# A graph layer on one core: a third gathered tile of every second block is fetched by single-row loads

### Which function is being tuned?

```python
# x: 6250 x 256, edge_attr: 206250 x 128, dst is sorted; all f32
h = relu(layernorm(x))
node_t = h @ W_node + b_node              # 6250 x 256
edge_t = edge_attr @ W_edge + b_edge      # 206250 x 256
messages = node_t[src] * edge_t
aggregated = segment_sum(messages, dst, num_segments=6250)
return x + aggregated @ W_out + b_out
```

### Which lines change?

In blocks 2, 4, ..., 24 tile 1 is no longer gathered by GpSimd. Its 128 rows go into a buffer of their own by single-row loads during the two blocks before: 40 on SyncE and 24 on ScalarE in each. Every block's list grows from 128 to 168 rows on SyncE and to 152 on ScalarE (without the third rows in the last). `SP_TURNS` and `ACT_TURNS` say how many rows of the pair and of the third tile follow each edge load and each seed. The batches of register reads are now 24 on both. The first message of such a block is multiplied in two halves, the second after a wait for the third tile's rows.

```diff
+SP_TURNS = [(21, 0)] * 2 + [(11, 10)] * 4 + [(21, 0)] * 2
+ACT_TURNS = [(4, 0)] * 2 + [(4, 1)] * 24 + [(4, 0)] * 6
+def fetch_order(turns):
+    pair, third, order = 0, TE, []
+    for n, m in turns:
+        order += [*range(pair, pair + n), *range(third, third + m)]
+        pair, third = pair + n, third + m
+    return order
-    SPLOAD, ACTLOAD = 32, 16
+    SPLOAD, ACTLOAD = 24, 16
+    SP3, ACT3 = 40, 24
+    SPN, ACTN = P + SP3, P + ACT3
+        third_rows = x_ring[:, 0, 2, :]
...
@@ SyncE
-            def fetch_rows(z, first, rows=16):
-                for n in range(first, first + rows):
+            def fetch_rows(z, turn, third):
+                first = sum(n + m for n, m in SP_TURNS[:turn])
+                for n in range(first, first + sum(SP_TURNS[turn])):
                     if n % SPLOAD == 0:
...
+                    q = sp_list[n]
+                    if q < P:
+                        sp.dma_start(row_pair[z][q:q + 1, 0, :].bitcast(U8), row_in_table(held[0][n % SPLOAD])
+                                     ).then_inc(sp_landed[z], 16)
+                    elif third:
+                        q += (0 if z else 64) - P
+                        sp.dma_start(third_rows[q:q + 1, :].bitcast(U8), row_in_table(held[0][n % SPLOAD])
+                                     ).then_inc(sp_third, 16)
...
+                        if (c, s) == (1, 0) and z == 0 and not (static and b == 0):
+                            sp.wait_ge(msg_ready, 32 * b + 1)
+                            sp.sem_inc(third_free, 1)
-                        fetch_rows(1 - z, 32 * c + 16 * s)
+                        fetch_rows(1 - z, 2 * c + s, not (static and b == NBLK - 1))
@@ GpSimd
+                    if third and j == 1:
+                        continue
...
+            with pool.Fori(1, NBLK // 2) as q:
+                gather_block(2 * q, True)
+                gather_block(2 * q + 1, False)
+            gather_block(NBLK - 1, True)
@@ ScalarE
+                    elif third:
+                        q += SP3 + (0 if z else 64) - P
+                        act.dma_start(third_rows[q:q + 1, :].bitcast(U8), row_in_table(held[0][n % ACTLOAD])
+                                      ).then_inc(act_third, 16)
...
-                        fetch_rows(1 - z, 32 * c + 4 * j)
+                        fetch_rows(1 - z, 8 * c + j, not (isinstance(b, int) and b == NBLK - 1))
@@ VectorE
+                if (c, u, r) == (0, 0, 0) and third_turn is not None:
+                    nc.vector.tensor_tensor(msg[:, q, 0, :], ps_E[q][:, 0, :], gathered[:, s, 2 * q, :], ALU.mult)
+                    dve.wait_ge(sp_third, 32 * SP3 * third_turn)
+                    dve.wait_ge(act_third, 32 * ACT3 * third_turn)
+                    nc.vector.tensor_tensor(msg[:, q, 1, :], ps_E[q][:, 1, :], third_rows, ALU.mult).then_inc(msg_ready, 1)
+                else:
+                    nc.vector.tensor_tensor(msg[:, q, :, :], ps_E[q][:], rows, ALU.mult).then_inc(msg_ready, 1)
```

More of the change, by code:

```diff
@@ L63, in gnn_program @@
         table_bytes = node_table.bitcast(U8).rearrange("n d -> (n d)")
-        row_at = nc.dram_tensor("row_at", (NBLK + 2, 2 * P), I32, kind="Internal").ap()
+        row_at = nc.dram_tensor("row_at", (NBLK + 2, SPN + ACTN), I32, kind="Internal").ap()
         x_ring = sb("x_ring", [P, 4, 4, D])
@@ L81, in gnn_program @@
         row_pair = [x_ring[:, 1, 1:3, :], pair_rows[:]]
-        row_calc = pair_rows[0:NBLK + 2, 0, :].bitcast(I32)
-        sp_idx = x_ring[0:1, 2, 2, :].bitcast(I32).rearrange("a (z p) -> a z p", z=2)
-        act_idx = x_ring[0:1, 1, 3, :].bitcast(I32).rearrange("a (z p) -> a z p", z=2)
+        third_rows = x_ring[:, 0, 2, :]
+        row_calc = pair_rows[0:NBLK + 2, :, :].rearrange("p t d -> p (t d)").bitcast(I32)[:, 0:SPN + ACTN]
+        sp_idx = [x_ring[0:1, 2, 2 + z, :].bitcast(I32)[:, 0:SPN] for z in range(2)]
+        act_idx = [x_ring[0:1, 1 - z, 3, :].bitcast(I32)[:, 0:ACTN] for z in range(2)]
         src_all = sb("src_all", [P, 64 * (NBLK + 1)], I32)
@@ L204, in gnn_program @@
         act_idx_seen = sem("act_idx_seen")
+        sp_third = sem("sp_third")
+        act_third = sem("act_third")
+        third_free = sem("third_free")
         raw_stats = sem("raw_stats")
@@ L307, in load_sp_indices @@
             def load_sp_indices(b, z):
-                sp.dma_start(sp_idx[:, z, :], row_at[bass.ds(b, 1), 0:P]).then_inc(sp_idx_loaded[z], 16)
+                sp.dma_start(sp_idx[z], row_at[bass.ds(b, 1), 0:SPN]).then_inc(sp_idx_loaded[z], 16)
             held = [None]
-            def fetch_rows(z, first, rows=16):
-                for n in range(first, first + rows):
+            sp_list = fetch_order(SP_TURNS)
+            def fetch_rows(z, turn, third):
+                first = sum(n + m for n, m in SP_TURNS[:turn])
+                for n in range(first, first + sum(SP_TURNS[turn])):
                     if n % SPLOAD == 0:
                         held[0] = nc.values_load_multi_w_load_instructions(
-                            sp_idx[0:1, z, n:n + SPLOAD], engines=[nc.sync.engine], min_val=0, max_val=(N - 1) * ROW,
+                            sp_idx[z][0:1, n:n + SPLOAD], engines=[nc.sync.engine], min_val=0, max_val=(N - 1) * ROW,
                             skip_runtime_bounds_check_because="src holds row numbers of x")[1]
-                    sp.dma_start(row_pair[z][n:n + 1, 0, :].bitcast(U8), row_in_table(held[0][n % SPLOAD])
-                                 ).then_inc(sp_landed[z], 16)
+                    q = sp_list[n]
[6 more added lines that the diff above has]
+                                     ).then_inc(sp_third, 16)
             def edge_block(b, z, turns):
@@ L384, in _, with gather @@
                 pool.wait_ge(node_stored[z], 16 * stores_in(z))
-            def gather(b, c, s, tiles=TPG):
+            def gather(b, c, s, tiles=TPG, third=False):
                 i = 4 * b + c
@@ L396, in gather, with gather_block @@
                                             ).then_inc(rows_landed[s][j // 4], 16)
-            def gather_block(b):
+            def gather_block(b, third):
                 for c in range(4):
@@ L401, in gather_block @@
                     few = c == 1 and not (isinstance(b, int) and b == 0) or c == 3 and isinstance(b, int) and b < MORE
-                    gather(b, c, 0, 6 if few else 8)
+                    gather(b, c, 0, 6 if few else 8, c == 0 and third)
                     gather(b, c, 1, 6 if c == 3 else 8)
[L404 to L407, removed]
+            gather_block(0, False)
+            gather_block(1, False)
+            with pool.Fori(1, NBLK // 2) as q:
+                gather_block(2 * q, True)
+                gather_block(2 * q + 1, False)
+            gather_block(NBLK - 1, True)
             pool.wait_ge(idx_staged, IT)
@@ L507, in load_act_indices, with fetch_rows @@
             def load_act_indices(b, z):
-                act.dma_start(act_idx[:, z, :], row_at[bass.ds(b, 1), P:2 * P]).then_inc(act_idx_loaded[z], 16)
+                act.dma_start(act_idx[z], row_at[bass.ds(b, 1), SPN:SPN + ACTN]).then_inc(act_idx_loaded[z], 16)
             held = [None]
-            def fetch_rows(z, first, rows=4):
-                for n in range(first, first + rows):
+            act_list = fetch_order(ACT_TURNS)
+            def fetch_rows(z, turn, third):
+                first = sum(n + m for n, m in ACT_TURNS[:turn])
+                for n in range(first, first + sum(ACT_TURNS[turn])):
                     if n % ACTLOAD == 0:
                         held[0] = nc.values_load_multi_w_load_instructions(
[L516 to L519, removed]
+                            act_idx[z][0:1, n:min(n + ACTLOAD, ACTN)], engines=[nc.scalar.engine], min_val=0,
+                            max_val=(N - 1) * ROW, skip_runtime_bounds_check_because="src holds row numbers of x")[1]
+                    q = act_list[n]
+                    if q < P:
+                        act.dma_start(row_pair[z][q:q + 1, 1, :].bitcast(U8), row_in_table(held[0][n % ACTLOAD])
+                                      ).then_inc(act_landed[z], 16)
+                    elif third:
+                        q += SP3 + (0 if z else 64) - P
+                        act.dma_start(third_rows[q:q + 1, :].bitcast(U8), row_in_table(held[0][n % ACTLOAD])
+                                      ).then_inc(act_third, 16)
             def seed_block(b, z, turns):
@@ L699, in one_hot, with landed @@
                                         ALU.is_equal).then_inc(sel_ready, 1)
-            def landed(b, c, s, h):
+            def landed(b, c, s, h, first_quads):
                 if h == 0:
-                    return 64 * (4 * b + c + 1)
+                    return first_quads + 64 * c + 64 if s == 0 else 64 * (4 * b + c + 1)
                 if s == 1:
@@ L710, in landed, with multiply @@
                 return 224 * b + (32 if c == 0 else 64 * c)
-            def multiply(b, c, u, r, turn):
```

(33 more changed lines are left out.)

### What does the profiler show before the change?

One profiled execution on the slowest core, in us unless ns is written; L12 is line 12 of the kernel. 1 busy time (PEld: TensorE's weight loads), 2 busy tenths in 40 slices (PEclk: granted clock), 3 DMA queues, 4 the chain that ended last, 5 costly groups with the idle time before them and its releaser, 6 DMA issues.

```text
span 1982.4 us, 49112 instructions
## 1 busy us (share of the span) xinstructions
PE 1728.0 (87%) x10495; PEld 1537.3 (78%) x10495; DVE 951.7 (48%) x2123; ACT 588.3 (30%) x1035; POOL 1486.1 (75%) x1571
## 2 busy tenths in 40 slices
PE   8779888888888888898888998988988888988887
PEld 6668877788777787787787887887877777877876
DVE  6455444445444445444444444444444444544444
ACT  6523223233233232232232232232222222232231
POOL 7677777777777777777777777777777777777775
PEclk9899999999999999998999998998998998998999
DMA  9755555555555655555556555555555555555554
GB/s 304 253 154 174 167 166 180 174 161 179 177 163 172 184 163 172 183 163 174 173 162 183 172 166 173 177 165 173 177 169 172 164 182 171 163 179 166 172 176 137
DMA packets 138496, 348.71 MB, mean 176 GB/s; under 512 B 36454, under 2 KB 57528, under 8 KB 138232
## 3 DMA queue, kind: packets, MB, share of 16 engines
q0 software_dynamic: 74976, 204.83, 35.5%
q1 hardware_dynamic: 50278, 132.01, 20.5%
q10 hardware_dynamic: 12978, 9.60, 1.6%
HBM read 333.45 MB, written 12.85 MB: 175 GB/s over the span
## 4 chain that ended last, share of the span: by engine, by line
POOL 25%; issue 25%; PE 18%; DMA 13%; ACTq 8%; DVE 7%; DVEq 2%; ACT 2%; POOLq 0%
POOL gathered L393 25%; DMA gathered<-node_table,src_stage 12%; PE ps_A L979 9%; PE ps_E L965 7%; ACTq L518 6%; DVE msg L733 4%; PE ps_E L939 1%; ACT ps_E L478 1%; DVEq L737 1%; ACTq L515 1%; DMA x_ring<-in_x 1%; PE ps_E L929 0%; ACT aT_sb L500 0%; DVE aggT L742 0%; DVE raw_stat L751 0%
## 5 line engine op out<-in xcount | busy, mean ns | idle before, releaser
L393 POOL DMA_INDIRECT gathered<-node_table,src_stage x1504 | 1429.2, 950 | 463.3 <-issue 422.0
L979 PEld LDWEIGHTS ps_A<-sel,msg 128*128 128x128 f32 x6440 | 881.0, 202 | 329.8 <-DVE msg L733 184.7
L979 PE MATMUL ps_A<-sel,msg 128*128 128x80 f32 x6440 | 884.2, 283 | 216.0 <-DVE msg L733 214.9
L965 PE MATMUL ps_E<-we_sb,e_sb 128*128 128x256 f32 x3224 | 909.9, 407 | 21.4 <-ACT ps_E L478 19.2
L478 ACT COPY ps_E<-bias 128x512 f32<-128x512 f32 x802 | 473.0, 590 | 1239.3 <-DVE msg L733 902.8
L733 DVE TENSOR_TENSOR msg<-ps_E,gathered 128x512 f32<-128x512 f32 x752 | 516.5, 687 | 512.3 <-DMA gathered<-node_table,src_stage 470.7
L965 PEld LDWEIGHTS ps_E<-we_sb,e_sb 128*128 128x128 f32 x3224 | 585.4, 201 | 77.1 <-ACT ps_E L478 22.6
L742 DVE TENSOR_TENSOR aggT<-aggT,ps_A 128x160 f32 x403 | 129.8, 322 | 349.2 <-PE ps_A L979 275.1
L696 DVE TENSOR_TENSOR sel<-ps_I,rel 128x320 f32<-128x320 f32 x403 | 194.5, 483 | 54.1 <-issue 46.7
L380 POOL DMA_INDIRECT raw<-in_x,src_early x50 | 47.6, 952 | 15.1 <-issue 15.1
L746 DVE COPY src_stage<-src_all 128x16 int32 (+1 forms) x100 | 18.7, 187 | 76.6 <-ACT aT_sb L500 76.6
(11 more groups left out here) (82 smaller groups left out, 284.6 us busy)
## 6 DMA issues: line engine op xcount, KB each, us to landing
e_sb<-in_edge SPq DMA_DIRECT2D x202, 512.0 KB
pair_rows<-node_table SPq DMA_DIRECT2D x1664, 1.0 KB
pair_rows<-node_table ACTq DMA_DIRECT2D x1664, 1.0 KB
x_ring<-node_table SPq DMA_DIRECT2D x1536, 1.0 KB
x_ring<-node_table ACTq DMA_DIRECT2D x1536, 1.0 KB
gathered<-node_table,src_stage POOLq DMA_INDIRECT x1508, 3.7
x_ring<-in_x SPq DMA_DIRECT2D x12, 512.0 KB, 6.4
node_table<-msg SPq DMA_DIRECT2D x24, 256.0 KB, 5.2
```

The costliest lines, as they stand in the source:

```text
L393: pool.indirect_dma_start(out=gathered[:, s, j, :], out_offset=None, in_=node_table, in_offset=bass.IndirectOffsetOnAxis(ap=src_stage[:, c ...
L965: last = nc.tensor.matmul(ps_E[j % 4][0:TE, t, :], e_sb[:, (j // 4) % 2, c * TE:(c + 1) * TE], we_sb[:], start=False, stop=True, skip_grou ...
L979: last = nc.tensor.matmul(ps_A[u % 2][:, h, 0:WIN], msg[0:TE, j % 4, t, h * P:(h + 1) * P], sel[0:TE, u % 2, 2 * r + t, :], start=(r == 0 ...
```

### What were the times without the change?

| what | value |
|---|---|
| median of 3 runs | 1981.12 us (1980.95 to 1983.24) |
| the profiled execution: time / span | 1984.19 / 1982.4 us |
| PE / PEld busy | 1728.0 (87%) / 1537.3 (78%) |
| POOL busy | 1486.1 (75%) |
| DVE / ACT busy | 951.7 (48%) / 588.3 (30%) |
| mean granted TensorE clock | 0.944 |
| chain that ended last, by engine | POOL 25%, issue 25%, PE 18%, DMA 13%, ACTq 8%, DVE 7% |

### What did the forecast say?

The prediction took GpSimd to bound the edge stage, never waiting for a free buffer. 1981.1 - 15.0 (twelve gathers left out) + 3 (margin lost in even blocks) = 1969 us, range 1964.5 to 1983.

### Faster or slower?

The edit cost 3.2% of the run time.

The changed kernel takes 2046.49 us, median of 5 runs (2040.05 to 2047.49), against 1981.44 us of the kernel before beside it: ratio 1.032, 95% interval 1.0309 to 1.0331. It is 65 us slower. One detail told ahead of the prediction was wrong: ScalarE's batches of register reads stay 16; only SyncE's became 24.

The account below looks back on a forecast made before the run.

Parts of the forecast that it names:

- the other side: VectorE falls behind through the longer ScalarE and SyncE lists; 36 us lost against 15 won, 2002 us; slower by over 0.2%: 0.14.
- The gathers left out: GpSimd's edge stage: one gather fewer in twelve blocks, all on the path, 12 x 1.25 = 15.0 us won.
- 5.1 us to spare ahead of quad 8: GpSimd, even blocks: message 9 ends at 1010.75 us, quad 8 waiting for it starts at 1015.83, a 5.1 us margin.
- the 0.8 us that the sum had left over: GpSimd's margin before quad 8: of 5.1 us, some 0.8 left after ScalarE's copy comes 3.0 later and GpSimd 1.25 earlier.
- a price of 3 us in all: Even blocks: most of the margin holds, a quarter of a microsecond lost in each, 12 x 0.25 = 3 us.
- can make edge loads late: SyncE's queue: its list grows by 40 rows of some 0.3 us, named only in the case for a slower kernel.
- GpSimd waits about 3 us in each even block: GpSimd, even blocks: waits because VectorE falls behind, 12 x 3 = 36 us, kernel 2002 us; slower by over 0.2%: 0.14.

### Why was the prediction wrong?

The prediction was 1969 us with a range to 1983; measured were 2046.5 us, 65 us above the kernel before, and more than the 2002 us that it gave for the other side. The main cause is SyncE's 40 extra rows a block: they fill the sequencer that also issues every edge load, and TensorE waits for edge features. With them left out and all else kept, the kernel takes 1977.2 us. With ScalarE's 24 extra rows left out and SyncE's kept it takes 2001.7 us, with both left out 1966.5 us. Of the 80 us between 1966.5 and 2046.5, SyncE's rows alone make 35, ScalarE's alone 11, and 34 come only with both.

The prediction took GpSimd for the bound throughout. With SyncE's rows alone it no longer is: SyncE's sequencer has 62% of the chain that ended last and GpSimd 0%. The time lost shows in GpSimd all the same: late edge loads make late products and messages, and GpSimd waits for the messages to free its buffers. What its gaps between gathers have over the plain 0.30 us adds up to 11.5 us with ScalarE's rows alone, 33.4 with SyncE's alone and 80.0 with both, close to what each kernel takes above 1966.5 us. With both lists, SyncE's length by itself does not set the time any more: with its register reads in six batches in place of seven, which was to win at least 17 us, the kernel takes 2042.4 us.

- The gathers left out are on the path and worth 15.0 us: right. With the third tile not fetched at all the kernel takes 1966.5 us, 14.2 us under the kernel before beside it.
- GpSimd has 5.1 us to spare ahead of quad 8, the gathers of a block that wait for messages 8 and 9: read rightly, but not all of it could be spent. Over blocks 4 to 23 the mean in the even ones is 5.3 us, and 4.2 us with the gather gone. Where GpSimd does wait for a message, its gather starts 0.81 us after the message's end (in 52 of the 54 such waits of the changed kernel, never sooner than 0.80). So 3.4 us were usable, and the 0.8 us that the sum had left over were nothing.
- ScalarE's list brings its copy `aT_sb`, which VectorE awaits before message 8, 3.0 us later and leaves some 0.8 us, at a price of 3 us in all: undersized. The term took two batches of 24 reads; in fact they are three of 16, the same 48 reads. Measured from the last gather of the block's first quad, ScalarE's list alone puts the copy 29.3 - 25.1 = 4.2 us later. That is 0.8 us more than was usable, and 12 x 0.8 = 9.6 us is close to the 9.3 us of gaps at quad 8 and to the measured 1977.2 - 1966.5 = 11 us.
- **The step that failed**: the sum had no term for SyncE. Its 40 rows stood only in the sentence on the other side, as something that "can make edge loads late". Adding up one block shows a full queue. 21 rows without a batch take 6.69 us, 0.32 each, so 168 rows take 53.8 us. Seven batches of 24 reads at 1.8 to 2.3 us are some 15 us, and eight edge loads with their gaps of 0.3 and 0.1 us some 6 us. The loop's turn, the other loads and the index row are 2 to 3 us. That is about 77 us, and a block has 74.4 us once the gather is gone. Before, it was 128 x 0.32 + 4 x 2.2 + 8 = 58 us. With SyncE's list alone a block measures 76.0 us, a little under this sum. The rows' and the batches' costs were in the trace of before, the latter for 32 reads.
- Its consequence was not seen either: SyncE's lateness reaches the start of the even blocks. Over the same blocks the multiply that ends message 0 of an even block starts 3.4 us after the first quad's last gather with neither list, 4.1 us with ScalarE's alone, 8.2 us with SyncE's alone and 9.2 us with both. That uses up margin which the prediction gave wholly to ScalarE.
- "GpSimd waits about 3 us in each even block", the way given for the other side: the wait came at that place in that size (39.8 us over 12 blocks), but it was given as the less likely case, and it is half of the 80 us of gaps. The rest stands at other quads, 22 us of it in the odd blocks.

The two lists do not add up: 11 and 35 us alone, 80 together. Part of that is the one margin in front of GpSimd that both draw on; at quad 8 of the even blocks the gaps are 9.3 us with ScalarE's list alone, 8.2 with SyncE's and 39.8 with both. It is not one place, though. With ScalarE's extra rows moved behind the `aT_sb` copy, those gaps fell to 6.5 us, others grew, and the time rose to 2057.6 us.

The other part is that the edge loads take longer to land. From issue to the last landing on the load's semaphore the mean over blocks 4 to 23 is 4.0 us in the kernel before, 4.0 with SyncE's list alone, 4.2 with ScalarE's alone and 6.5 with both, and 8.7 us with ScalarE's rows moved. Bytes are not the reason: with the third tile's loads cut to 64 bytes it is 6.1 us, and the kernel takes 2041.4 us. Nor is it the whole load. An edge load leaves sixteen landing marks on its semaphore (counted where the trace has all sixteen). The fifteenth comes a mean of 3.8 us after the issue in the kernel before and 4.0 us in the changed one; the sixteenth comes at 4.0 and at 6.6 us, and at 8.9 us with ScalarE's rows moved. The load's first packet starts 1.1 to 1.2 us after the issue in both. So one of sixteen parts is late and the others are not. A single row leaves two marks, not sixteen. That fits single rows of both queues standing in one line with that part, at one of the 16 DMA engines; which engine moved a row was not read from any trace, so this is argued and not shown. How far the later landings, and how far the shared margin, make the 34 us beyond 11 + 35 stays open.

The Trainium skill, DMA: Bandwidth & Descriptors, in the section Issuing engines are not separate DMA queues, says that DMAs started on several engines run on the same 16 DMA engines and interleave, and that starting them in parallel saves only the sequencers' time, "which is usually small relative to the DMA itself". Here that time is a price: 0.32 us from row to row on SyncE in every trace, for 1 KB or for 64 bytes, and 168 of them a block.

### What carries over to other kernels?

Before work is moved from the bounding engine to a queue, add up that queue's whole period: rows, register reads, the other loads, the loop's turn. Compare it with the period that is left after the gain; where nothing is left over, count the queue as the new bound, above all when it also issues the loads that feed TensorE. A margin in front of the bounding engine is smaller than the distance in the timeline by the time that a met wait takes to start the next instruction (0.81 us here), and it can be spent only once: list everything that will draw on it before giving it to one term. When a wait disappears at the place that was treated while the time does not fall, look for it at the other places, by the bounding engine's gaps added up over the run. And where a load lands late, look whether all of its parts are late or one.

### What did the runs show of the hardware?

- A single-row DMA with its address in a register costs SyncE's sequencer 0.32 us from row to row, whichever size it moves, and also when ScalarE issues at the same time. A batch of 24 reads puts 1.8 us ahead of the first row at a turn's start and 2.25 us in the middle of a turn (8.95 against 6.69 us for 21 rows).
- A gather of GpSimd that waits for a VectorE multiply starts 0.81 us after the multiply's end, in 52 of the 54 waits of the changed kernel and in all 12 of the one with ScalarE's rows alone.
- The last row that ScalarE issues for a block's pair lands a median of 4.9 us after its issue in the kernel before, 7.6 us in the changed one and 11.5 us with ScalarE's extra rows two a seed behind the copy. With those rows placed at the end of the block (2091.5 us), VectorE stood up to 12.8 us for them.
- With 320 rows a block on the two queues, edge loads of 512 KB land in 6.5 us in place of 4.0, though the bytes moved in a second are no more (171 against 176 GB/s). With 296 rows (SyncE's list) and 280 (ScalarE's) the mean was 4.0 and 4.2 us, so it set in between these and 320; and at the same 320 it was 8.7 us with ScalarE's extra rows bunched. Only the last of a load's sixteen landings comes late: 6.6 us against 4.0, where the fifteenth has 4.0 against 3.8.
- The Trainium skill, Perfetto Trace Analysis, in the section DMA Instruction — HWDGE (DVE, Sync), says that such DMAs use a block that generates their descriptors and that the DVE and Sync sequencers share. Waiting for such a block shows in no run here: with ScalarE issuing more rows, SyncE's own time from row to row stayed 0.32 us, and an edge load's first packet still started 1.1 to 1.2 us after its issue.
